# Local attention: means, centring and squares of the next chunk moved ahead of the scores and the softmax

**Profiler page.** The page is one execution under the profiler, slowest core; times in us unless marked ns, Lnnn a source line. Parts: engine busy times, 40 slices in busy tenths (PEclk is TensorE's granted clock), DMA queues, the critical chain, the costliest instruction groups (busy, mean ns, idle before and its releaser), DMA issues. The chain is left out here.

```text
span 3429.9 us, 93656 instructions
## 1 busy us (share of the span) xinstructions
PE 3245.2 (95%) x35098; PEld 2020.8 (59%) x35456; DVE 2278.7 (66%) x2934; ACT 1730.5 (50%) x2998; POOL 2180.5 (64%) x2409
## 2 busy tenths in 40 slices
PE   7999999999999889999999999968997988999999
PEld 4566666666666546666666666635555985444444
DVE  6888888788886578878878888648885444222221
ACT  7455555555555745555555555536664521333322
POOL 6699999999999679999999999955553000000000
PEclk9999999999999999999999999979998999999999
DMA  2000000000000100000000000022221760101010
GB/s 74 1 8 12 6 6 12 6 6 12 6 6 14 45 2 8 12 6 6 12 6 6 10 9 6 14 80 78 77 78 53 201 218 19 37 24 37 24 37 19
DMA packets 71866, 110.99 MB, mean 32 GB/s; under 512 B 6592, under 2 KB 41920, under 8 KB 71744
## 3 DMA queue, kind: packets, MB, share of 16 engines
q1 hardware_dynamic: 66272, 100.26, 9.8%
q10 hardware_dynamic: 5472, 9.13, 0.8%
HBM read 75.81 MB, written 25.17 MB: 29 GB/s over the span
## 5 line engine op out<-in xcount | busy, mean ns | idle before, releaser
L433 POOL TENSOR_TENSOR p_low<-probs 128x384 bf16<-128x384 f32 x2048 | 1865.2, 933 | 199.3 <-ACT probs L343 116.1
L343 ACT ACTIVATE probs<-sT 128x512 f32<-128x512 f32 x2048 | 1111.9, 595 | 900.6 <-PE sT L200 899.9
L490 DVE TENSOR_REDUCE chunk_max<-s_max 128x1 f32<-128x1024 f32 x960 | 1174.2, 1223 | 377.1 <-PE s_max L190 371.1
L213 PE MATMUL acc<-g_sb,probs 128*128 128x129 bf16 x8192 | 861.9, 221 | 5.0 <-POOL p_low L433 4.4
L215 PE MATMUL acc<-g_sb,p_low 128*128 128x65 bf16 x8192 | 832.5, 193 | 0.0
L213 PEld LDWEIGHTS acc<-g_sb,probs 128*128 128x128 bf16 x8192 | 739.0, 98 | 132.0 <-POOL p_low L433 13.3
L215 PEld LDWEIGHTS acc<-g_sb,p_low 128*128 128x128 bf16 x8192 | 728.8, 98 | 120.4 <-issue 0.6
L200 PE MATMUL sT<-q,kl 128*128 (+1 forms) x2048 | 777.2, 379 | 19.1 <-issue 0.4
L199 PE MATMUL sT<-q,kh 128*128 (+1 forms) x1698 | 645.5, 380 | 0.0
L190 PE MATMUL s_max<-kh,q 128*128 128x512 bf16 x1920 | 575.2, 381 | 7.0 <-DVE chunk_max L490 6.9
L496 DVE TENSOR_TENSOR p_low<-probs 128x256 bf16<-128x256 f32 x1024 | 526.7, 514 | 61.9 <-ACT probs L343 61.7
(11 more groups left out here) (110 smaller groups left out, 2716.2 us busy)
## 6 DMA issues: line engine op xcount, KB each, us to landing
band<-in_taps SPq DMA_DIRECT2D x128, 225.0 KB
x_ring<-in_x SPq DMA_DIRECT2D x16, 512.0 KB, 3.7
x_res<-in_x SPq DMA_DIRECT2D x32, 256.0 KB, 2.8
x_scratch<-y SPq DMA_DIRECT2D x32, 256.0 KB, 2.2
window_x_in<-x_scratch SPq DMA_DIRECT2D x16, 512.0 KB, 3.8
v_sb<-window_vt SPq DMA_DIRECT2D x256, 32.0 KB
o_scratch<-window_o_sb ACTq DMA_DIRECT2D x16, 512.0 KB, 3.1
osum<-o_scratch SPq DMA_DIRECT2D x4, 2048.0 KB, 15.7
```

The costliest lines, as they stand in the source:

```text
L213: nc.tensor.matmul(out, p_high[:, u % 4, cols], g_sb[:, 2 * u + k, :], start=u == 0 and k == 0 and t % 2 == 0, stop=False, skip_group_chec ...
L343: nc.scalar.activation(probs[:, u % 4, k * GROUP:(k + 1) * GROUP], sT[:, SCORE_BANK[j]], ACT.Exp).then_inc(exped, 1)
L433: last = nc.gpsimd.tensor_tensor(p_low[:, u % 4, cols], probs[:, u % 4, cols], p_high[:, u % 4, cols], ALU.subtract)
L490: nc.vector.tensor_reduce(chunk_max[:, p:p + 1], s_max[:].rearrange("p h n -> p (h n)"), X, ALU.max).then_inc(pair_free, 1)
```

**Timings so far.**

| | before |
|---|---|
| median of 3 runs | 3428.58 us (3427.07 to 3430.0) |
| profiled execution, time | 3431.74 us |
| profiled execution, span | 3429.9 us |
| granted TensorE clock, mean | 0.981 |
| TensorE busy | 3245.2 us (95%) |
| VectorE busy | 2278.7 us (66%) |
| GpSimd busy | 2180.5 us (64%) |
| ScalarE busy | 1730.5 us (50%) |

**Task.**

```python
def _ln(x, g, b):
    m = x.mean(-1, keepdims=True)
    v = ((x - m) ** 2).mean(-1, keepdims=True)
    return (x - m) / jnp.sqrt(v + EPS) * g + b

xn = _ln(xf, norm1_g, norm1_b).reshape(B, H, W, C)
xw = xn.reshape(B, nw, WS, nw, WS, C).transpose(0, 1, 3, 2, 4, 5).reshape(B * nw * nw, N, C)
qkv = (xw @ qkv_w.T + qkv_b).reshape(-1, N, 3, NH, hd).transpose(2, 0, 3, 1, 4)
q, k, v = (qkv[0] * SCALE, qkv[1], qkv[2])
attn = jnp.einsum('whnd,whmd->whnm', q, k)
attn = jax.nn.softmax(attn + bias[None], axis=-1)
out = jnp.einsum('whnm,whmd->whnd', attn, v).transpose(0, 2, 1, 3).reshape(-1, N, C)
```

**Modification.** In each step TensorE now takes the means of chunk m + 1 ahead of the scores of chunk m - 1. VectorE centres chunk m + 1 ahead of all bias and maximum work. ScalarE squares it ahead of the first exponent and the evictions, and GpSimd adds the squares of the two channel halves ahead of the first subtraction. The instructions and their sizes are the same as before.

```diff
@@ GpSimd, attend
+                if normalising:
+                    sum_squares(n + 2)
                 subtract(0)
                 subtract(1)
                 normalise(0)
                 subtract(2)
-                if normalising:
-                    sum_squares(n + 2)
                 subtract(3)
                 for p in range(1, PAIRS):
                     normalise(p)
@@ TensorE, step
                 n = m - 1
-                if attend:
-                    scores(n)
                 if normalise:
                     if attend:
                         pe.wait_ge(vt_ready, 2 * m + 1)
                     else:
                         pe.wait_ge(centered, 2)
                     mean(m + 1)
+                if attend:
+                    scores(n)
                 pe.wait_ge(xn_ready, m + 2)
@@ ScalarE, step
                 n = m - 1
+                if normalise:
+                    square(m + 1)
                 if attend:
                     exponent(n, 0)
                 queries(m)
                 if attend:
                     exponent(n, 1)
-                if normalise:
-                    square(m + 1)
-                if attend:
                     exponent(n, 2)
                 keys(m)
@@ VectorE, step
                 n = m - 1
+                if normalise:
+                    center(m + 1, 1 - k)
                 if attend:
                     bias_and_max(n, 0)
                     bias_and_max(n, 1)
-                if normalise:
-                    center(m + 1, 1 - k)
-                if attend:
                     denominators(n, 0)
                     bias_and_max(n, 2)
                 queries(m)
```

**Forecast.** The prediction took a ring through TensorE and ScalarE as the bound; 7 x 1.9 + 7 x 0.8 = 19 us on 3428.6, less a little overlap, gave 3446 us, range 3434 to 3458, slower 0.80.

**After the run.** Run time went up by 0.52%.

The changed kernel takes 3446.42 us (median of 5 runs, 3440.31 to 3448.13), the kernel before 3428.14 us beside it. The ratio is 1.0052 with a 95% interval of 1.0037 to 1.0066: slower, by 18 us. The profiled execution took 3447.66 us (span 3445.9).

What follows compares the result with a forecast made beforehand.

Steps and rivals of the forecast that it cites:

- A ring of the last weighing, output copy, affine and projections: Window stage: TensorE's last weighing, ScalarE's output copy and affine, then TensorE's projections set the pace; 14 chunks with attention and normalisation.
- the first exponent is 2.1 us late: ScalarE: behind the affine come square (1.05), GpSimd's sum (1.27) and first subtraction (1.04); start 2542.8 instead of 2540.75.
- VectorE's eviction of the queries ends 2.1 us late: VectorE, behind denominator, third bias and maximum: it ends near 2546.5 instead of 2544.41, and TensorE's fourth projection needs it.
- At the second turn 1.9 us are left in the first kind of chunk and 0.8 in the second: TensorE's second softmax transpose: delay left per chunk, summed as 7 x 1.9 + 7 x 0.8 = 19 us.
- Moving mean and centring forward removes a wait: TensorE's projection, every other chunk: the 1.21 us wait for the centred input goes, at most 7 x 1.1 = 8 us.
- A table load ahead of the square: ScalarE, head of the loop body: a new load of 1.28 us could add 9 us.
- The other side: First exponent and denominator have slack, projections go through, only the removed wait counts: 3421 us; faster was given 0.10.

**Why the prediction was right, and where its steps were not.**

The forecast was 3446 us, slower, by a delayed softmax; measured were 3446.42 us against 3428.14. The main cause stands. GpSimd's sum of the squares, 1.27 us, comes ahead of the first subtraction of the softmax and delays it, and the evictions and turns that free TensorE's banks follow the softmax. With that one instruction put back in its old place the kernel took 3438.21 us, 8.2 us less; with it right behind the second subtraction 3434.69 us, which is 11.7 of the 18.3 us. A second part as large was not foreseen as a cost: with only the mean and the centring moved the kernel took 3436.53 us, 8.3 us slower than before. The square on ScalarE matters little. With it early and the sum in its old place the kernel was 1.7 us slower than with mean and centring alone, with it early and the sum behind the second subtraction 1.8 us faster, and neither difference is clear of noise.

The chunks alternate between two kinds. In the first the projections waited for the affine only, in the second also for the centred input.

- *A ring of the last weighing, output copy, affine and projections sets the pace.* Held. Two chunks went from 40.82 to 43.11 us, and the affine stayed 0.59 us behind the output copy in both.
- *The affine is followed by square (1.05), sum (1.27) and subtraction (1.04), so that the first exponent is 2.1 us late.* Held in the first kind: it starts 3.32 us behind the affine's end, where it started 1.31 us behind, 2.0 us late. In the second kind it was 1.5 us late (3.41 us behind, where it had been 1.90). With the sum put back in its old place it started 2.26 us behind in the first kind.
- *VectorE's eviction of the queries ends 2.1 us late, and the fourth projection waits for it.* Held but for the size. In the first kind it ended 6.86 us behind the affine's end (2517.35 against 2510.49), where it had been 4.97, so 1.9 us late, and the projection waited 0.34 us. ScalarE's eviction of the queries stands behind the first exponent as well and cost more, 0.76 us; the prediction did not name it.
- *At the second turn 1.9 us are left in the first kind of chunk and 0.8 in the second.* Both terms were too large: behind the affine's end the second turn came at 10.35 against 8.75 us, that is 1.6, and at 10.44 (2542.40 against 2531.96) against 9.87 us, that is 0.6. The 13 steady chunks took 14.8 us more in the traces, not the 17 to 18 that the terms give.
- *Moving mean and centring forward removes a wait, worth at most 8 us, and what it moves is already in the sum.* The wait went: 7.9 us of waits for the centred input before, none after. In the full change this shows: the second kind lost 0.6 us at the second turn and the first kind 1.6, 1.0 us apart, where the forecast had 1.1. But what the move pushes back was put at nothing, and as a step by itself this failed: moved alone, mean and centring made the kernel 8.3 us slower. Centring, 1.28 us on VectorE, now stands ahead of the bias additions, and the mean, 1.12 us on TensorE, ahead of the scores. In the first kind, which never had the wait, the first bias addition began 0.58 us ahead of the affine's end instead of 1.78, and the second turn came 0.54 us later. In the full change the subtraction waits longer still for the sum of the squares: the first maximum ended 0.86 us behind the affine's end (2511.35 against 2510.49), and the subtraction began 2.25 us behind it (2512.74). So there the sum hides the later bias work, and the forecast could leave it out of this chain without missing the time.
- *Nothing is said of the first chunks.* Missed: the stretch from the first affine to the third took 3.4 us more in the profiled execution. Of this, 2.2 us came in the second step, where the scores no longer fill the wait for the values' eviction; with mean and centring moved alone the stretch took 2.4 us more than before (40.33 against 37.98 us). The other 1.2 us go with the moment at which the clock rose. That the total was met so closely is therefore partly chance: some 3 us too much in the steady chunks, 3.4 us left out ahead of them, and 2.0 us less behind them in the traces, where nothing was changed.
- *A table load ahead of the square could add 9 us.* Did not happen: the square follows the affine at once and the load of 1.28 us stands behind it, ahead of the exponent. The window stage has 15 loads ahead of exponents and 15 ahead of square roots, as before.
- *The other side: the first exponent has slack, only the removed wait counts, 3421 us.* Refuted: of the 2.0 us by which the first exponent came late, 1.6 us were left at the second turn. With square and sum moved but mean and centring left in place, the first exponent came 4.4 to 4.9 us late and the kernel took 3491.77 us.

The table load's 1.28 us is also what the Trainium skill has, in "ScalarE: Activation LUTs", section "What ACT_TABLE_LOAD costs": about 1283 ns. The same section counts about 2.66 us for a whole switch of sets. The trace differs: with the sum put back, the square ended at 2505.35 and the exponent began at 2506.66, 1.31 us later with the load in between, and the measurement decides. By the 2.66 us of that section of the Trainium skill the first exponent would, as an estimate, have come 1.35 us later still.

What stays open: mean and centring were only moved together, so which of them costs more is not shown. The better place for the sum, among the two that don't delay the first subtraction, is within the noise of the times.

**What to carry to other kernels.**

A wait that shows on the busiest engine need not be worth its length: here 7.9 us of waits went and the kernel became 8.3 us slower. Look at what the work that you pull forward pushes back on its own engine, and follow that to the next wait. An instruction with slack belongs behind the first link of the chain that others wait for, above all on an engine that has one strict list and a wait in front of the instruction: moving the sum of squares behind two instructions brought back 11.7 of the 18.3 us lost. When several engines' orders are changed at once, time the parts in steps, as one can cost what another hides.

**What the runs showed of the hardware that was not expected.**

In the first step TensorE had stood idle for 5.34 us before the first projections, and the granted clock was 0.50 (1.2 GHz) while they ran at first, in both kernels. Kernel before:

```profile
2296.85 3.66 PE L818 MATMUL window_pj<-window_xn,window_qkvw_sb 128*128 128x512 f32 x4 [5.34 <-ACT window_xn L964]
```

The full clock (1.00, 2.4 GHz) came back at a different moment. Each row below has a stretch, the busy time in it of PE, PEld (TensorE's weight loads), DVE, ACT and POOL, then the granted clock, the DMA share and GB/s. Kernel before:

```profile
2298.00:2300.00 2.00, 2.00 (x4) 0.88 (x3) 0.00 (x0) 0.00 (x0) 0.00 (x0) 0.50 0.75 205
2300.00:2302.00 2.00, 2.00 (x5) 0.76 (x4) 0.00 (x0) 1.45 (x2) 0.00 (x0) 0.93 0.74 208
```

The changed kernel:

```profile
2298.00:2300.00 2.00, 2.00 (x3) 0.76 (x3) 0.00 (x0) 0.00 (x0) 0.96 (x1) 0.50 0.80 214
2300.00:2302.00 2.00, 2.00 (x3) 0.68 (x2) 0.00 (x0) 0.69 (x1) 0.00 (x0) 0.50 0.72 199
2302.00:2304.00 2.00, 2.00 (x6) 0.93 (x5) 0.68 (x1) 0.00 (x0) 0.00 (x0) 0.88 0.25 90
```

The step from the first affine to the second took 16.71 us before and 17.89 us after. The three other kernels with the early square (sum put back, sum behind the second subtraction, only square and sum moved) have the same order of work in this step as the changed kernel, and took 16.66 to 16.68 us. So these 1.2 us of the profiled execution go with the moment at which the clock rose and not with the order of the work. The Trainium skill, in "TensorE: Matmul & The Clock Gate", Part 1, says that this ramp to the full clock varies from run to run of one kernel. The traces agree so far: kernels with the same order of work in this step differ by 1.2 us in it. Each was traced once, so how often it comes late is not shown.
